# Layer norm's scaling moved from GpSimd to VectorE, with a re-ordered start, in a four-sublayer transformer kernel

## The chip, the cores and the metric

The kernel runs on one core of a Trainium2 chip. The metric is the device time of one execution in microseconds (us); lower is better. The engines of the core are TensorE (PE, matmuls; its weight loads are listed as PEld), VectorE (DVE), ScalarE (ACT), GpSimd (POOL) and SyncE (SP, which here only issues DMAs). Each engine runs its own instructions in the order in which they are written, and waits on semaphores for the others.

## The reference

x has 8 batches of 512 rows by 128 columns, float32. Four sublayers follow each other, each on a layer norm of the running x: causal attention with 16 heads of 8 columns; an RWKV channel mix; causal attention with rotary positions; the same channel mix with the same weights.

```
ln(x)  = (x - mean(x)) / sqrt(var(x) + 1e-5)            # over the 128 columns
x = x + attn_a(ln(x))      # q,k,v,o projections, 16 heads, causal softmax, scale 8**-0.5
x = x + ffn(ln(x))         # xr, xk = mixes of row t and row t-1
                           # sigmoid(xr @ W_r.T) * (relu(xk @ W_k.T)**2 @ W_v.T)
x = x + attn_b(ln(x))      # as attn_a, q and k rotated, scale 128**-0.5
x = x + ffn(ln(x))
```

## The kernel before

One attention with the channel mix behind it, for one batch, is a unit; there are 16: units 0 to 7 are the first layer (attn_a and ffn) of the eight batches, units 8 to 15 the second (attn_b and ffn). The program is written out as bodies u = -3 to 17. Body u holds the scores of unit u, and beside them the work of its neighbours: the first layer norm and the projections of unit u + 2, the splitting of the queries and keys of unit u + 1, the end of the attention of unit u - 1, and the channel mix of unit u - 2. A body has four slots s = 0 to 3, one for each group of four heads, and a slot has 12 steps i. The order on each engine is fixed by hand: for each slot and step, every engine's code lists what it does there, and waits on semaphores.

In each step PE makes a piece of scores for the row maximum (`pass1`, line 346), a piece of transposed scores for the exponential (`pass2`, line 362), and at some steps the product of probabilities and values (`times_v`, line 378). VectorE takes the maximum of each pass 1 piece (`row_max`, line 683), ScalarE the exponential of each pass 2 piece (`exps`, line 531), GpSimd masks the diagonal blocks (`mask`, line 858). Each pass has a ring of three PSUM banks, so PE can be at most three pieces ahead of VectorE or ScalarE. All other matmuls (transposes and projections) go through a single PSUM bank named `shared`; the table `ROUNDS` says at which step of which slot each is made, and for which unit (its third number is the distance to u). A round waits until the round before it has been taken out of the bank, mostly by ScalarE (`take`).

Two layer norms per unit go through `bn_stats`/`bn_aggr` on VectorE (`stats`, line 698; `mean_var`, line 706), then GpSimd: `inv_std` (line 867 adds eps, line 869 raises to the power -0.5) and `normalise` (line 878), four instructions of 128 columns, one for each 128 rows. The first norm (of x, tile `xn0`) is turned by the round `xn_t` (line 399), the second (of `x_mid`, the sum after the attention, tile `xn1`) by `fx_t` (line 443); both tiles are shown as `xn`. After `fx_t` ScalarE copies to `fx`, and `fk` (line 450) and `fr` (line 458) use it.

Queries and keys are split into three bfloat16 parts: ScalarE casts (`cast_part`, lines 606 and 609), GpSimd subtracts (`rest`, lines 908 and 910). In the second layer they are rotated first: VectorE multiplies by the cosines (`rotate_cos`, line 751), GpSimd by the sines (line 895), and adds (line 899); the first cast waits for that sum. SP writes the parts to DRAM (`send_terms`, line 276) and fetches them in the matmuls' layout (`aug`, line 286); row maxima go the same way (line 298).

At the start GpSimd sets `ident`, `ident_b`, `causal` and the value tile `v_aug`, VectorE the constant part of `aug`; the semaphore `setup` counts ten such settings, and every engine waits for all ten.

Of the kernel before, what the change touches and what calls it, by code (L numbers as in the profile page):

```python
# [55 lines left out]
    [(3, "xn_t", 2, 0), (4, "max_t", 0, 0), (9, "fx_t", -2, 0), (11, "fk", -2, 0)],  # L56
    [(3, "fr", -2, 0), (4, "max_t", 0, 1), (8, "fv", -2, 0), (11, "qproj", 2, 0)],
# [41 lines left out]
def build(nc, x_d, w_d, wf_d, mu_d, rope_d, out_d):  # L99
    with ExitStack() as ctx:  # L100
# [21 lines left out]
        spill = sb("spill", [P, 2, GH * P_LEN], BF16)  # L122
        eps_t = sb("eps_t", [P, TILES])
# [41 lines left out]
        x_in = [sem(f"x_in{i}") for i in range(3)]  # L165
        w_all_in, const_in, rope_in = sem("w_all_in"), sem("const_in"), sem("rope_in")
# [24 lines left out]
        SETUP = 10  # L191
# [47 lines left out]
        def _(sp):  # L239
# [5 lines left out]
            load_x(0, x_in[0])  # L245
# [18 lines left out]
            def send_terms(v):  # L264
# [13 lines left out]
            def fetch_terms(v, g):  # L278
# [3 lines left out]
                sp.wait_ge(terms_out, due(sp, (v + 1) * (16 * len(TERM_RUNS))))  # L282
                sp.wait_ge(p2_full, due(sp, (v - 1) * (P2_UNITS * GROUPS) + P2_UNITS * (g + 1)))
# [43 lines left out]
        def _(pe):  # L327
# [4 lines left out]
            def pass1(u, g, i):  # L332

                if not active(u):
                    return
                if i == 0:
                    pe.wait_ge(aug_in[g], due(pe, (u + 1) * 32))
# [179 lines left out]
        def _(act):  # L517
            act.wait_ge(setup, SETUP)

# [21 lines left out]
            def take(v, name, k):  # L541
# [21 lines left out]
                elif name == "vproj":  # L563
                    act.wait_ge(pv_full, due(act, (v - 1) * GROUPS))
# [46 lines left out]
            def body(u):  # L611
                for s in range(SLOTS):
                    for i in range(STEPS):
# [44 lines left out]
        def _(dve):  # L658
            dve.memset(fx[:, 0:1], 0.0).then_inc(setup, 1)
# [3 lines left out]
            for par in range(2):  # L663

                ones = slice(HALF * par + HALF // 2, HALF * (par + 1))
                dve.memset(aug[ones, 1, :, :].rearrange("p a n -> p (a n)").bitcast(F32), TWO_MINUS_ONES).then_inc(setup, 1)
            dve.wait_ge(x_in[0], 16)
# [376 lines left out]
```

## Time and profile before

| | |
|---|---|
| runs of the kernel before | 780.31, 781.04, 785.73 us; median 781.04 us |
| the profiled execution | 781.0 us, of which 779.3 us are the span of its instructions |
| PE | busy 665.1 us, 85% |
| DVE | busy 530.1 us, 68% |
| POOL | busy 499.1 us, 64% |
| ACT | busy 498.3 us, 64% |
| granted TensorE clock, mean over the span | 0.919 |

The busy times are unions over one execution. A timeline row gives the start and length in us, the engine and line, the operation, out<-in with shapes, and how many instructions it merges; in brackets stands the idle time of the engine before it and what ended it. A granted clock of 1.00 is TensorE's upper level (2.4 GHz), 0.50 its lower (1.2 GHz). Body 4 is the stretch from about 194 to 237 us, body 10 that from about 457 to 504 us; bodies 2 to 6 fill 109.55 to 320.60 us and bodies 7 to 13 320.60 to 639.71 us, counted from one first matmul of `vproj` to the next.

### The profile page before, as it was taken

The numbers are of one execution on the slowest core, as the hardware profiler recorded it, in microseconds if no ns is written. First come the engines' busy times: TensorE is split into PE (matmuls) and PEld (weight loads), VectorE is DVE, ScalarE is ACT, GpSimd is POOL, SyncE is SP. The second block draws the span as 40 slices with busy tenths as digits, with TensorE's granted clock in tenths as the row PEclk, the third lists the DMA queues.
The fourth block names the chain that finished last, engine by engine and source line by source line (L and its number), as shares of the span: only waits on it lengthen the run. The fifth ranks groups of instructions, "written<-read, shape, count | busy, mean of one in ns | idle before, by whom it ended". The sixth has DMA issues, their size and how long they took to land.

```text
span 779.3 us, 16852 instructions
## 1 busy us (share of the span) xinstructions
PE 665.1 (85%) x5440; PEld 300.7 (39%) x5440; DVE 530.1 (68%) x2427; ACT 498.3 (64%) x1073; POOL 499.1 (64%) x829
## 2 busy tenths in 40 slices
PE   2489898989898998979797997979799798989855
PEld 0123343434343444434343443434344343434333
DVE  3187785968678695959587694867769486777220
ACT  1247876877777786767576675767677586666710
POOL 7254757485857667685948768495786848554522
PEclk9999998999899999999798897979999797999975
DMA  6422313113131313223132322303232221310200
GB/s 199 141 77 70 124 43 112 55 51 116 41 106 44 123 44 124 70 94 80 43 103 70 124 70 94 77 25 124 69 124 71 94 76 46 104 42 24 83 13 13
DMA packets 52375, 62.36 MB, mean 80 GB/s; under 512 B 5056, under 2 KB 38720, under 8 KB 52160
## 3 DMA queue, kind: packets, MB, share of 16 engines
q1 hardware_dynamic: 52288, 61.30, 26.9%
q8 instruction: 43, 0.70, 0.4%
q14 instruction: 44, 0.36, 0.2%
HBM read 29.03 MB, written 27.26 MB: 72 GB/s over the span
## 4 chain that ended last, share of the span: by engine, by line
PE 52%; DVE 16%; POOL 15%; issue 6%; SPq 4%; ACT 4%; DMA 4%; POOLq 0%; ACTq 0%; DVEq 0%
PE pv L378 12%; PE p L346 10%; DVE spill L683 9%; POOL xn L878 7%; PE shared L450 7%; PE p L362 5%; PE shared L406 4%; PE shared L458 4%; SPq L298 3%; DMA aug<-nmax_t 3%; POOL rstd L869 2%; PE shared L411 2%; PE shared L443 2%; PE shared L465 2%; DVE bn L698 2%
## 5 line engine op out<-in xcount | busy, mean ns | idle before, releaser
L683 DVE CUSTOM_DVE_ANT_0 spill<-p,causal 128x128 bf16<-128x128 f32 (+3 forms) x1024 | 443.0, 485 | 183.2 <-PE p L346 180.7
L531 ACT ACTIVATE probs<-p 128x512 f32<-128x512 f32 (+2 forms) x768 | 364.3, 525 | 81.1 <-PE p L362 76.2
L346 PE MATMUL p<-aug 48*128 48x128 bf16 (+3 forms) x1024 | 242.3, 323 | 16.5 <-DMA aug<-terms 8.7
L362 PE MATMUL p<-aug 51*128 51x512 bf16 (+3 forms) x1024 | 235.4, 319 | 7.3 <-DMA aug<-nmax_t 6.3
L858 POOL TENSOR_SCALAR_AFFINE_SELECT probs<-probs 128x512 f32<-128x512 f32 x256 | 161.2, 637 | 97.4 <-ACT probs L531 97.3
L378 PE MATMUL pv<-probs,v_aug 128*32 128x512 f32 (+3 forms) x2048 | 198.0, 460 | 0.0
L346 PEld LDWEIGHTS p<-aug 48*128 48x128 bf16 x1024 | 71.6, 97 | 206.6 <-DVE rmax L683 123.4
L683 DVE DVE_READ_ACCUMULATOR2_ANT rmax<- 128x1 f32 x1024 | 84.5, 83 | 0.0
L362 PEld LDWEIGHTS p<-aug 51*128 51x128 bf16 x1024 | 72.8, 97 | 25.7 <-DMA aug<-nmax_t 10.8
L378 PEld LDWEIGHTS pv<-probs,v_aug 128*32 128x32 f32 x2048 | 41.2, 110 | 56.7 <-issue 48.1
L450 PE MATMUL shared<-fx,w_mix 128*128 128x512 f32 x64 | 52.3, 965 | 3.9 <-ACT fx L584 3.0
L918 POOL TENSOR_TENSOR x_sb<-gated,x_mid 128x512 f32<-128x512 f32 x16 | 20.6, 1286 | 50.1 <-DVE gated L759 50.1
L878 POOL TENSOR_SCALAR xn<-x_sb,mv,rstd 128x128 f32<-128x128 f32 x64 | 50.6, 803 | 1.7
L878 POOL TENSOR_SCALAR xn<-x_mid,mv,rstd 128x128 f32<-128x128 f32 x64 | 50.0, 794 | 1.7
L417 PE MATMUL shared<-ident_b,nmax_p 128*12 128x128 bf16 x256 | 25.4, 223 | 27.2 <-ACT xn_t L548 24.9
L406 PE MATMUL shared<-xn_t,w_all 128*128 128x512 f32 x64 | 40.7, 721 | 5.6 <-ACT xn_t L548 3.0
L584 ACT COPY fx<-shared 128x512 f32<-128x512 f32 x16 | 9.4, 588 | 50.8 <-PE shared L443 50.8
L575 ACT COPY nmax_t<-shared 12x512 bf16<-12x512 bf16 x64 | 36.3, 568 | 8.6 <-PE shared L417 8.5
L443 PE MATMUL shared<-ident,xn 128*128 128x128 f32 x64 | 15.1, 379 | 28.4 <-POOL xn L878 28.4
L908 POOL TENSOR_TENSOR qk_rest<-qk_rot,parts 128x512 f32<-128x512 f32 x32 | 37.0, 1158 | 3.4 <-ACT parts L606 3.4
L417 PEld LDWEIGHTS shared<-ident_b,nmax_p 128*12 128x12 bf16 x256 | 15.8, 88 | 60.1 <-POOL nmax_p L849 32.4
L867 POOL TENSOR_TENSOR ve<-mv,eps_t 128x4 f32<-128x4 f32 x32 | 6.4, 199 | 49.9 <-DVE mv L706 49.9
(65 smaller groups left out, 694.5 us busy)
## 6 DMA issues: line engine op xcount, KB each, us to landing
aug<-terms SPq DMA_DIRECT2D x128, 192.0 KB, 3.5
terms<-parts SPq DMA_DIRECT2D x32, 384.0 KB, 3.1
terms<-parts SPq DMA_DIRECT2D x32, 256.0 KB, 3.2
terms<-parts SPq DMA_DIRECT2D x32, 128.0 KB, 3.1
aug<-nmax_t SPq DMA_DIRECT2D x256, 3.0 KB
qk_sw<-qk SPq DMA_DIRECT2D x16, 256.0 KB, 3.7
x_sb<-in_x SPq DMA_DIRECT2D x8, 256.0 KB, 5.8
out<-x_sb SPq DMA_DIRECT2D x8, 256.0 KB, 3.0
```

Of the source, the lines that this page charges most:

```text
L346: last = pe.matmul(out[:, n_, :], aug[row:row + TERM_ROWS, 0, pair, qt * P:(qt + 1) * P], aug[row:row + TERM_ROWS, 1, pair, 0:length], sta ...
L362: last = pe.matmul(p2[:, i % RING, m * width:(m + 1) * width], aug[row:row + AUG_ROWS, 1, pair, kt * P:(kt + 1) * P], aug[row:row + AUG_RO ...
L378: last = pe.matmul(pv[OW * j:OW * (j + 1), kt * P:SEQ], v_operand(v, kt, g, j), probs[g % 2][:, j, P_OFF[kt]:P_OFF[kt] + SEQ - kt * P], st ...
L406: last = pe.matmul(shared[:, :], weight(v, w), xn_t[v % 2][:, :], start=True, stop=True)
L417: last = pe.transpose(shared_b[0:4 * PARTS, tile_t(t)], nmax_p[:, t, :, :, :].rearrange("p a b k -> p (a b k)"), ident_b[:, :])
L450: last = pe.matmul(shared[:, :], w_mix[:, 1, old, :], fx[:, 1 - old:1 - old + SEQ], start=(old == 0), stop=(old == 1))
L531: act.activation(dst, src, ACT.Exp).then_inc(exp_done, 1)
L575: act.copy(nmax_t[:, :], shared_b[0:4 * PARTS, 0:SEQ]).then_inc(taken[name], 1)
L683: last = dve.tensor_tensor_reduce(out=spill[:, g % 2, GH * P * (qt * (qt + 1) // 2) + j * length:GH * P * (qt * (qt + 1) // 2) + (j + 1) * ...
L858: pool.affine_select(out=blk, in_=blk, compare_op=ALU.is_ge, fill=0.0, base=0, pattern=[[0, GH], [1, P]], channel_multiplier=-1).then_inc( ...
L878: pool.tensor_scalar(xn[which][:, t * P:(t + 1) * P], x[:, t * P:(t + 1) * P], mv[which][:, t, 0:1], rstd[which][:, t:t + 1], ALU.subtract ...
L908: pool.tensor_tensor(qk_rest[:, half], qk_rot[:, half], parts[:, 0, side, :], ALU.subtract).then_inc(rest0, 1)
```

## The change

- `normalise` moves from GpSimd to VectorE, for both norms. The first norm's stands at the same step as before (slot 0, step 8); the second norm's at slot 1, step 6, behind that step's `row_max`.
- On VectorE the sum `x_mid`, its statistics and its mean and variance stand one step earlier in slot 1, and `rotate_cos` of the queries at step 1 of slot 3, where it stood at step 5.
- The round `xn_t` is made at step 2 of slot 1 (before: 3), `fr` at step 1 of slot 2 (before: 3); ScalarE's `take` of `fr` moves along. ScalarE's cast of the keys moves behind its copy of `xn_t`.
- For unit 0 alone: x comes in four transfers with a semaphore each; VectorE does the subtractions of the splitting; the settings of `aug` stand behind the mean and variance, those of `v_aug` behind `inv_std`, and `setup` counts six. ScalarE runs a one-element exponential ahead of everything.
- `send_terms` waits for the queries' parts alone before the first three transfers, and for the keys' before the last three.

```diff
 ROUNDS = [
     [(3, "vproj", 0, 0), (4, "max_t", -1, 3), (6, "attn_t", -2, 0), (10, "oproj", -2, 0)],
-    [(3, "xn_t", 2, 0), (4, "max_t", 0, 0), (9, "fx_t", -2, 0), (11, "fk", -2, 0)],
-    [(3, "fr", -2, 0), (4, "max_t", 0, 1), (8, "fv", -2, 0), (11, "qproj", 2, 0)],
+    [(2, "xn_t", 2, 0), (4, "max_t", 0, 0), (9, "fx_t", -2, 0), (11, "fk", -2, 0)],
+    [(1, "fr", -2, 0), (4, "max_t", 0, 1), (8, "fv", -2, 0), (11, "qproj", 2, 0)],
...
-            load_x(0, x_in[0])
+            for t in range(TILES):
+                sp.dma_start(x_sb[:, t * DM:(t + 1) * DM], xr[0][:, t, :]).then_inc(x_tile[t], 16)
...
-                sp.wait_ge(part0, due(sp, (v + 1) * 2))
-                sp.wait_ge(part1, due(sp, (v + 1) * 2))
-                sp.wait_ge(part2, due(sp, (v + 1) * 2))
...
-                for side, t0, n, part, step in TERM_RUNS:
+                for at, (side, t0, n, part, step) in enumerate(TERM_RUNS):
+                    if at % PARTS == 0:
+                        sp.wait_ge(part0, v * 2 + side + 1)
+                        sp.wait_ge(part1, v * 2 + side + 1)
+                        sp.wait_ge(part2, v * 2 + side + 1)
...
         def _(act):
+            act.wait_ge(warm_set, 1)
+            act.activation(warm[:, 1:2], warm[:, 0:1], ACT.Exp)
             act.wait_ge(setup, SETUP)
...
                             if i == 1:
                                 cast_part(u + 1, 0, 0)
-                                cast_part(u + 1, 0, 1)
                             if i == 2:
                                 take(u + 2, "xn_t", 0)
+                                cast_part(u + 1, 0, 1)
...
                     last = dve.bn_aggr(mv[which][:, t, :], bn[which][:, t, :])
                 last.then_inc(ln_mv[which], 1)
+                if v == 0 and which == 0:
+                    for par in range(2):
+                        ones = slice(HALF * par + HALF // 2, HALF * (par + 1))
+                        dve.memset(aug[ones, 1, :, :].rearrange("p a n -> p (a n)").bitcast(F32), TWO_MINUS_ONES).then_inc(operands_set, 1)
...
+            def normalise(v, which, x, t):
+                if not active(v):
+                    return
+                if t == 0:
+                    dve.wait_ge(ln_rstd[which], v + 1)
+                    dve.wait_ge(made["fx_t" if which else "xn_t"], v)
+                dve.tensor_scalar(xn[which][:, t * P:(t + 1) * P], x[:, t * P:(t + 1) * P], mv[which][:, t, 0:1],
+                                  rstd[which][:, t:t + 1], ALU.subtract, ALU.mult).then_inc(ln_done[which], 1)
...
+            def first_rest(v, k, side):
+                if v != 0:
+                    return
...
+                    dve.tensor_tensor(qk_rest[:, half], qk_rot[:, half], parts[:, 0, side, :], ALU.subtract).then_inc(rest0, 1)
...
+                            if i == 8:
+                                first_normalise(u + 2, 0)
...
                         if s == 1:
-                            if i == 1:
+                            if i == 0:
                                 add_attn(u - 2)
-                            if i == 2:
+                            if i == 1:
                                 stats(u - 2, 1, x_mid, 0)
...
-                            if i == 3:
+                            if i == 2:
                                 mean_var(u - 2, 1)
+                            if i == 6:
+                                normalise(u - 2, 1, x_mid, 0)
...
         def _(pool):
-            pool.memset(v_aug[:, :, :, :, :, :], 0.0).then_inc(zeroed, 1)
-            pool.wait_ge(zeroed, 4)
-            for side in range(2):
-                pool.memset(v_aug[:, :, :, :, 2 * side, DH:HW], 1.0).then_inc(setup, 1)
+            pool.wait_ge(zeroed, 3)
...
-                            if i == 8:
-                                first_normalise(u + 2, 0)
...
                                 mask(u - 1, 2, 3)
                                 inv_std(u - 2, 1)
-                                normalise(u - 2, 1, x_mid, 0)
```

GpSimd's queue in slot 0 of body 10 stood as follows, from the norm of unit 12 on (`inv_std`, `normalise`, a mask, the rotation of unit 11, a mask):

```order
L867 TENSOR_TENSOR ve<-mv,eps_t 128x4
L869 TENSOR_TENSOR rstd<-ve,mhalf 128x4
L878 TENSOR_SCALAR xn<-x_sb,mv,rstd 128x128 x4
L858 AFFINE_SELECT probs<-probs 128x4x128
L895 TENSOR_TENSOR qk_rest<-qk_sw,rope 128x1024
L899 TENSOR_TENSOR qk_rot<-qk_rot,qk_rest 128x1024
```

The same place now:

```order
L924 TENSOR_TENSOR ve<-mv,eps_t 128x4
L926 TENSOR_TENSOR rstd<-ve,mhalf 128x4
L915 AFFINE_SELECT probs<-probs 128x4x128
L942 TENSOR_TENSOR qk_rest<-qk_sw,rope 128x1024
L946 TENSOR_TENSOR qk_rot<-qk_rot,qk_rest 128x1024
```

The four instructions of the norm are gone from between the inverse deviation and the rotation; nothing else moved there.

VectorE's queue at the start of the program stood so (the settings of `aug`, then the statistics of units 0, 1 and 2):

```order
L661 MEMSET mhalf 128x4
L666 MEMSET aug 32x2048 x2
L698 BN_STATS bn<-x_sb 128x6 x4
L706 BN_AGGR mv<-bn 128x2 x4
L698 BN_STATS bn<-x_sb 128x6 x4
L706 BN_AGGR mv<-bn 128x2 x4
```

And now:

```order
L675 MEMSET mhalf 128x4
L707 BN_STATS bn<-x_sb 128x6 x4
L715 BN_AGGR mv<-bn 128x2 x4
L721 MEMSET aug 32x2048 x2
L757 TENSOR_SCALAR xn<-x_sb,mv,rstd 128x128 x4
L707 BN_STATS bn<-x_sb 128x6 x4
L715 BN_AGGR mv<-bn 128x2 x4
L757 TENSOR_SCALAR xn<-x_sb,mv,rstd 128x128 x4
L772 TENSOR_TENSOR qk_rest<-qk_rot,parts 128x512 x2
L774 TENSOR_TENSOR parts<-qk_rest,parts 128x512 x2
```

The settings of `aug` moved behind the first unit's mean and variance, and stand ahead of its normalisation in the queue; the norms and unit 0's subtractions are new in it.

## Rows read from the trace of the kernel before

**Rows 1.** Windows: length, busy PE, PEld, DVE, ACT, POOL; PEclk, DMA share, GB/s.

```profile
109.55:320.60 211.05, 195.24 (x1703) 90.85 (x1701) 160.75 (x754) 154.03 (x336) 142.02 (x251) 0.94 0.25 77
320.60:639.71 319.11, 285.62 (x2383) 128.84 (x2381) 233.61 (x1063) 217.82 (x470) 232.48 (x367) 0.91 0.29 83
639.71:684.01 44.30, 38.76 (x335) 18.02 (x333) 31.76 (x144) 29.63 (x65) 29.02 (x47) 0.88 0.31 90
684.01:779.30 95.29, 69.45 (x542) 35.44 (x540) 36.91 (x158) 43.45 (x93) 38.62 (x65) 0.84 0.11 32
```

**Rows 2.** Waits of PE: for whom; us in total, times, longest us.

```profile
PE shared L443 <- POOL xn L878: 28.4, 16, 6.9
PE shared L417 <- ACT xn_t L548: 24.9, 8, 3.5
```

**Rows 3.** Timeline of PE, body 4: start, us, line, operation; idle before and releaser.

```profile
209.79 1.12 PE L443 MATMUL shared<-ident,xn 128*128 128x128 f32 x4 [2.53 <-POOL xn L878]
...
211.75 3.75 PE L450 MATMUL shared<-fx,w_mix 128*128 128x512 f32 x4
```

**Rows 4.** Windows around that wait in body 4 (columns as in Rows 1).

```profile
206.00:209.50 3.50, 1.14 (x14) 0.39 (x14) 2.15 (x8) 1.10 (x3) 3.40 (x5) 1.00 0.01 4
209.51:216.33 6.82, 6.45 (x24) 2.79 (x28) 1.67 (x7) 2.85 (x7) 6.74 (x10) 0.50 0.22 60
```

**Rows 5.** Timeline of POOL, the same stretch of body 4.

```profile
205.47 1.03 POOL L869 TENSOR_TENSOR rstd<-ve,mhalf 128x4 f32<-128x4 f32 x1
206.61 3.13 POOL L878 TENSOR_SCALAR xn<-x_mid,mv,rstd 128x128 f32<-128x128 f32 x4
```

**Rows 6.** DVE in body 4: a window of the stretch, then one timeline row.

```profile
198.40:208.15 9.75, 8.45 (x88) 3.80 (x81) 9.60 (x47) 8.44 (x19) 7.57 (x14) 1.00 0.15 43
...
205.89 0.56 DVE L683 CUSTOM_DVE_ANT_0 spill<-p,causal 128x384 bf16<-128x384 f32 x1
```

**Rows 7.** Timelines of POOL, ACT and PE, body 10.

```profile
460.85 3.21 POOL L878 TENSOR_SCALAR xn<-x_sb,mv,rstd 128x128 f32<-128x128 f32 x4
464.02 0.64 POOL L858 TENSOR_SCALAR_AFFINE_SELECT probs<-probs 128x512 f32<-128x512 f32 x1
464.62 2.37 POOL L895 TENSOR_TENSOR qk_rest<-qk_sw,rope 128x1024 f32<-128x1024 f32 x1
467.13 2.36 POOL L899 TENSOR_TENSOR qk_rot<-qk_rot,qk_rest 128x1024 f32<-128x1024 f32 x1
...
461.55 1.75 ACT L531 ACTIVATE probs<-p 128x384 f32<-128x384 f32 x4
...
469.58 1.14 ACT L606 CAST parts<-qk_rot 128x512 bf16<-128x512 f32 x2 [3.92 <-POOL qk_rot L899]
...
471.83 0.38 PE L417 MATMUL shared<-ident_b,nmax_p 128*12 128x128 bf16 x4 [3.50 <-ACT xn_t L548]
```

**Rows 8.** DVE timelines; then L751 and L878: ns min/median/max.

```profile
19.32 0.29 DVE L807 TENSOR_SCALAR w_mix<-w_ffn,mu 128x128 f32<-128x128 f32 x1
...
461.76 0.85 DVE L751 TENSOR_TENSOR qk_rot<-qk,rope 128x512 f32<-128x512 f32 x1
...
L751 DVE TENSOR_TENSOR qk_rot<-qk,rope x16: 686/687/852, 314.2 to 644.5; 128x512 f32<-128x512 f32 x16
...
L878 POOL TENSOR_SCALAR xn<-x_sb,mv,rstd x64: 788/794/876, 9.0 to 599.6; 128x128 f32<-128x128 f32 x64
```

**Rows 9.** Timeline of the start, all engines.

```profile
3.70 1.76 DVE L666 MEMSET aug<- 32x2048 f32 x1 [0.48 <-DMA x_sb<-in_x]
...
6.10 0.87 DVE L698 BATCH_NORM_STATS2 bn<-x_sb 128x6 f32<-128x128 f32 x4 [0.63 <-POOL causal L827]
...
13.45 1.28 ACT L548 ACT_TABLE_LOAD   x1 [13.45 <-PE shared L399]
...
20.97 1.13 ACT L606 CAST parts<-qk_rot 128x512 bf16<-128x512 f32 x2
...
26.30 3.85 SPq L276 DMA_DIRECT2D terms<-parts  x6
```

More of the change, by code:

```diff
@@ L165, in build @@
         x_in = [sem(f"x_in{i}") for i in range(3)]
+        x_tile = [sem(f"x_tile{t}") for t in range(TILES)]
+        operands_set, warm_set = sem("operands_set"), sem("warm_set")
         w_all_in, const_in, rope_in = sem("w_all_in"), sem("const_in"), sem("rope_in")
@@ L282, in fetch_terms @@
                 sp.wait_ge(terms_out, due(sp, (v + 1) * (16 * len(TERM_RUNS))))
+                if v == 0 and g == 0:
+                    sp.wait_ge(operands_set, 4)
                 sp.wait_ge(p2_full, due(sp, (v - 1) * (P2_UNITS * GROUPS) + P2_UNITS * (g + 1)))
@@ L335, in pass1 @@
                     return
+                if u == 0 and g == 0 and i == 0:
+                    pe.wait_ge(operands_set, 4)
                 if i == 0:
@@ L661, in _ @@
             dve.memset(mhalf[:, :], -0.5).then_inc(setup, 1)
[L663 to L667, printed above, removed]
             dve.sem_inc(x_ready, BATCH)
@@ L711, in first_stats @@
                     return
+                if v == 0:
+                    dve.wait_ge(x_tile[t], 16)
                 if t == 0:
-                    if isinstance(v, int) and v < 3:
+                    if 0 < v < 3:
                         dve.wait_ge(x_in[v], 16 if v < 2 else 16 * (BATCH - 2))
@@ L732, in divide, with first_normalise @@
                     .then_inc(taken["onat"], 1)
+            def normalise(v, which, x, t):
[6 more added lines that the diff above has]
+                                  rstd[which][:, t:t + 1], ALU.subtract, ALU.mult).then_inc(ln_done[which], 1)
+            def first_normalise(v, t):
+                if active(v):
+                    normalise(v, 0, x_at(v), t)
+            def first_rest(v, k, side):
+                if v != 0:
+                    return
+                half = slice(side * SEQ, (side + 1) * SEQ)
+                dve.wait_ge((part0, part1)[k], due(dve, v * 2 + (side + 1)))
+                if k == 0:
+                    dve.tensor_tensor(qk_rest[:, half], qk_rot[:, half], parts[:, 0, side, :], ALU.subtract).then_inc(rest0, 1)
+                else:
+                    dve.tensor_tensor(parts[:, 2, side, :], qk_rest[:, half], parts[:, 1, side, :],
+                                       ALU.subtract).then_inc(part2, 1)
             def add_attn(v):
@@ L780, in body @@
                                 stats(u - 2, 1, x_mid, 3)
-                            if i == 3:
+                            if i == 2:
                                 mean_var(u - 2, 1)
+                            if i == 6:
+                                normalise(u - 2, 1, x_mid, 0)
+                                normalise(u - 2, 1, x_mid, 1)
+                                normalise(u - 2, 1, x_mid, 2)
+                                normalise(u - 2, 1, x_mid, 3)
+                                first_rest(u + 1, 0, 0)
+                            if i == 8:
+                                first_rest(u + 1, 0, 1)
+                            if i == 10:
+                                first_rest(u + 1, 1, 0)
                         if s == 2:
+                            if i == 0:
+                                first_rest(u + 1, 1, 1)
                             if i == 8:
@@ L786, in body @@
                         if s == 3:
+                            if i == 1:
+                                rotate_cos(u + 2, 0)
                             if i == 2:
                                 divide(u - 1, 0)
-                            if i == 5:
-                                rotate_cos(u + 2, 0)
                             if i == 7:
@@ L869, in inv_std @@
                 pool.tensor_tensor(rstd[which][:, :], ve[which][:, :], mhalf[:, :], ALU.pow).then_inc(ln_rstd[which], 1)
-            def normalise(v, which, x, t):
-                if not active(v):
-                    return
-                if t == 0:
-                    pool.wait_ge(ln_rstd[which], due(pool, v + 1))
-                    pool.wait_ge(made["xn_t" if which == 0 else "fx_t"], due(pool, v))
-                pool.tensor_scalar(xn[which][:, t * P:(t + 1) * P], x[:, t * P:(t + 1) * P], mv[which][:, t, 0:1],
-                                   rstd[which][:, t:t + 1], ALU.subtract, ALU.mult).then_inc(ln_done[which], 1)
-            def first_normalise(v, t):
-                if active(v):
-                    normalise(v, 0, x_at(v), t)
+                if v == 0 and which == 0:
+                    pool.memset(v_aug[:, :, :, :, :, :], 0.0).then_inc(zeroed, 1)
+                    pool.wait_ge(zeroed, 4)
+                    for side in range(2):
+                        pool.memset(v_aug[:, :, :, :, 2 * side, DH:HW], 1.0).then_inc(operands_set, 1)
             def rotate(v, step):
@@ L901, in rest @@
             def rest(v, k, side):
-                if not active(v):
+                if not active(v) or v == 0:
                     return
```

18 lines of the change are left out of this document (9 added, 9 removed).

## The prediction

> **What bounds the kernel now.** I read the page first, whose busy shares the table above gives. PE is busy for 85% of the span, every other engine for at most 68%, so PE's idle time and its clock are what a change can win. The windows by stage [rows 1] then split the span: bodies 2 to 6 take 211.05 us with 195.24 busy at a mean clock of 0.94, bodies 7 to 13 take 319.11 us with 285.62 busy at 0.91. So each stage loses twice, by idling and by a lowered clock.
>
> PE's waits name the first loss [rows 2]. Behind `normalise` of the second norm (the round L443) PE idled 16 times, 28.4 us; behind ScalarE's copy of `xn_t` (the round L417) 8 times, 24.9 us. Body 4 shows the first [rows 3]: PE stood 2.53 us before L443, until GpSimd had written `xn1`. GpSimd's timeline [rows 5] shows why: `rstd` ends at 206.50, and four instructions of 0.78 us follow, 3.13 us in all. The clock [rows 4] is the second loss: from 206.00 to 209.50 PE was busy 1.14 us of 3.50, and the next 6.82 us ran at a granted 0.50, the lower level; there `fk` (L450) took 3.75 us [rows 3].
>
> In the second layer GpSimd works through the first norm (3.21 us), a mask and the two halves of the rotation (2.37 and 2.36 us) [rows 7]. ScalarE's first cast waits 3.92 us for the rotation, its copy of `xn_t` stands behind the cast, and PE waits 3.50 us at L417 for the copy. 24.9 us is about seven such bodies, 7 to 13.
>
> **The change part by part.** All sums are made against the profiled execution, 781.0 us (span 779.3 and 1.7 around it), which is the median of the three runs.
>
> *The price of the norm on VectorE.* Nothing of before runs it there. The nearest rows are a scaling of the same shape with a per-row factor, 0.29 us [rows 8], so 1.16 us for four if nothing overlaps, and four `bn_stats` of the same 128 columns, 0.87 us together [rows 9]. I take 0.87, since neighbours on VectorE overlap there as they would here, and keep 0.8 and 1.2 as ends. GpSimd is relieved of 6.3 us in each full body, VectorE gets 1.75.
>
> *The second norm, bodies 2 to 6.* VectorE has no room there: it is busy 9.60 of the 9.75 us from 198.40 on [rows 6]. Its new work is therefore on the path. In body 4 the third `row_max` piece of 384 columns, behind which the norm now stands, starts at 205.89 [rows 6] and gives way at about 206.36. The first norm in slot 0 pushes that by 0.87 to 207.23; `rstd` is there by then, because the sum and the statistics stand a step earlier and ended at 206.50 even so [rows 5]. The norm ends at 208.1, and L443 starts at 208.15 where it started at 209.79 [rows 3]. PE keeps some 0.8 us of its 2.53: 1.7 us back per body, 5 x 1.7 = 8.5. The clock: in body 4 the low stretch cost half of its 6.45 busy us, 3.2 [rows 4]. I walk on from 208.15 at the upper level: transposes half of 1.12, ScalarE's copy 0.6, a piece of each pass, `fk` half of 3.75 [rows 3]; it ends at about 211.5 instead of 215.50. Of these 4.0 us 1.65 are the wait, so 2.3 of 3.2 come back; the rest goes to `row_max` and the copy, which stand close behind PE. I take two thirds for every body. In the stage 6% of 195.24 busy us, 11.7, is lost; 7.8 comes back. Together 16.3.
>
> *Bodies 7 to 13.* With the first norm off GpSimd the rotation starts up to 3.21 us earlier, but the mask between them waits for the first of the four exponentials from 461.55 on, 0.44 us each, so till 462.0; from there 0.64, 2.37 and 2.36 us and the gaps between them bring the sum to 467.55, and the cast to 467.65 where it stood at 469.58 [rows 7]. Behind it only one cast, not two (1.14 us for two), stands ahead of the copy: that is 0.57 us more. So the copy is 2.5 us earlier, and of PE's 3.50 us 1.0 is left: 7 x 2.5 = 17.5. Clock: 9% of 285.62 is 25.7 us, two thirds of it 17.1. Together 34.6. The wait at L443 in these bodies is small already: 28.4 less 6.9 and six times 2.53 leaves 6.3 over nine bodies. I count nothing for it.
>
> *Bodies 14 to 17.* Body 14 has no first norm to move; a part of its clock loss (12% of 38.76 is 4.7) comes back, 3.0. Body 15 has the wait of body 4: 3.0, a little under the 3.3 of the mean above. Body 16 is half empty: 2.3, two thirds of that, an estimate. In body 17 nothing lies beside the norm, PE stands 6.9 us [rows 2], and 3.13 becomes 0.87: 2.3. Together 10.6; the last stage's mean clock of 0.84 over 69.45 busy us [rows 1] has room for it.
>
> *The start.* The statistics began at 6.10, released by GpSimd's `causal`, while x was there by 3.70 [rows 9]. With `v_aug` set later `setup` is done early, and x decides. Four transfers cost three more issues; at 0.64 us each (3.85 for six, [rows 9]) the last lands at about 5.5, so the statistics gain about 1.4. But VectorE's queue holds the two settings of `aug` ahead of the first norm: 1.76 each with 0.48 before it, 4.5 us, under which GpSimd's `inv_std` hides. Mean and variance end at 5.9, settings at 10.4, norm at 11.3. The first transposes ended at 13.45 [rows 9] and take 1.12 like L443 [rows 3], so they started at 12.3: 1.0 won. The table load of 1.28 us, which ScalarE began only after the transposes, goes from this path to the wait for x: 1.3 won. Splitting: two casts and four GpSimd subtractions went from 20.97 to 26.30, 5.3 us. Now the second cast stands behind the transposes and copy of unit 1 (about 1.8 us), the subtractions cost 0.69 on VectorE (L751's 687 ns has the same shape and two SBUF inputs, [rows 8]), and the first three transfers leave 3.9 us, the rest 4.6 us behind the first cast: 1.3 won. Together 3.6, ends 1.5 and 5.
>
> *At nothing:* `fr` and `rotate_cos` a few steps earlier. `fr` needs ScalarE's copy of `fk`, one exponential and one copy behind `fk` (0.44 to 0.6 us each [rows 7]); two steps and `times_v` on PE cover that, and without the cover it costs up to 16 x 0.5 = 8. Bodies -1 to 1 have no `fx_t`; VectorE's 0.87 there against GpSimd's 3.2 less, from 2 slower to 2 faster.
>
> Sum: 3.6 + 16.3 + 34.6 + 10.6 = 65.1. 781.0 - 65.1 = 716.
>
> **The rivals.**
>
> *A. VectorE waits for GpSimd's port once per norm.* The trace shows that the two disturb each other: `rotate_cos` takes 687 ns, and 852 at most; the one at 461.76 overlaps the norm on GpSimd, whose longest instruction is 876 ns where 794 is the median [rows 7, 8]. So each lost 0.1 to 0.2 us, far less than a whole instruction, and I added nothing for it in the sum. If instead VectorE waits for the end of what GpSimd has in flight, the norm in slot 0 waits up to 0.64 us (mask) in the first layer and 1.9 in the second (the sine product of 2.37, begun just before), and the second norm 1.2 (`rest`, which follows `rstd` and has half the columns of the sine product): 5 x 1.8 + 7 x 3.1 + 2 = 33, giving 749. The Trainium skill, "SBUF — State Buffer", "Who interferes with whom", says that a VectorE scaling in a two-port mode and a GpSimd instruction exclude each other for a whole instruction, and that two SBUF inputs do so against GpSimd's reads. By that rule this case would hold; the 852 ns of [rows 8] speak against a whole instruction, but no row has a scaling beside a busy GpSimd.
>
> *B. Slower: the port is lost at every instruction.* VectorE's four scalings each let one GpSimd instruction through. The second norm then waits 4 x 0.9 (rest and mask by turns), 3.6 us in 15 bodies, 54 us; the first 0.64 + 2.37 + 2.36 + 0.64 = 6.0 us in 7 bodies and 0.64 in 5, 45 us. 716 + 99 = 815. It decides from 65 / 30 = 2.2 us per norm on; between A and B lies no change. For it: `rest` follows `rstd` directly. Against it: L751's 0.165 us.
>
> *C. The clock stays down.* The remaining 0.8 to 1.0 us of waiting might still let it fall in each body. If the clock's part (7.8 + 17.1) does not come back: 741. Against it: from 198.40 to 208.15 PE idled 1.30 of 9.75 us and the clock stayed at 1.00 [rows 6].
>
> *D. The start does not do what it says.* Settings ahead of the norm and four transfers eat what they save: 720, inside the forecast's range.
>
> **How the numbers follow.** A measurement of this kernel tells changes of about 1% from none. Forecast 0.62 (own range 703 to 730), with D in it; A 0.18; C 0.11; B 0.04; the lock between A and B, within 1%, 0.05. The low end is the forecast with all of the clock back (11.7 + 25.7 instead of 24.9, 12 us) and a little of the 1.0 us waits: 700. The high end takes in A and C up to 749. Left out are B, the case of no change and a little of both ends. Faster by over 1%: 0.62 + 0.18 + 0.11 = 0.91; the same 0.05; slower 0.04.
>
> **What would show it.** Right: L443's wait under 1 us in bodies 2 to 6 and L417's near 1 in bodies 7 to 13, mean clock of both stages 0.98 or more, `fk` near 2 us, ScalarE's wait for the rotation near 2. A is right if the four scalings stretch beyond 1.5 us where GpSimd is busy; C if the waits are short and `fk` still takes over 3 us; the start if the first pass 1 matmul comes 3 to 4 us earlier. The prediction is wrong if VectorE, full in slots 0 and 1, sets a pace that PE can't regain, which would show as PE waiting for `row_max` there.

## The result and the profile after

The changed kernel takes 789.48 us (median of 9 runs, 786.97 to 792.6) against 782.63 for the kernel before beside it: the ratio is 1.0089, 95% interval [1.0063, 1.0115]. It is 0.9% slower, where 716 us, 8% faster, had been forecast.

The windows by stage after, cut as in [rows 1] (length, busy time of PE, PEld, DVE, ACT, POOL, clock, DMA share, GB/s):

```profile
107.20:323.85 216.65, 198.43 (x1702) 92.22 (x1701) 180.48 (x794) 155.34 (x336) 112.64 (x211) 0.94 0.25 75
323.85:658.23 334.38, 285.56 (x2383) 128.97 (x2381) 285.83 (x1119) 216.49 (x470) 193.65 (x311) 0.89 0.28 79
658.23:702.26 44.03, 38.91 (x334) 18.07 (x333) 34.89 (x148) 29.66 (x65) 25.95 (x43) 0.88 0.33 92
702.26:787.70 85.44, 64.89 (x542) 33.34 (x540) 40.54 (x170) 43.49 (x93) 29.33 (x53) 0.90 0.13 36
```

Body 2 starts 2.35 us earlier than before; bodies 2 to 6 take 5.6 us more, bodies 7 to 13 15.3 more, body 14 0.3 less, the rest 9.85 less. That is +8.4 us, the difference of the two spans (787.7 and 779.3).
PE's waits after, where [rows 2] named GpSimd's norm and ScalarE's copy:

```profile
PE p L355 <- DVE rmax L692: 47.9, 23, 5.4
PE shared L452 <- DVE xn L757: 26.3, 15, 4.8
...
PE shared L426 <- ACT xn_t L559: 0.3, 1, 0.3
```

The 24.9 us behind `xn_t` are gone, as forecast. The 28.4 us at the second norm are still 26.3, and a new wait of 47.9 us stands before pass 1: `row_max`, queued behind the norm on VectorE, comes late. Body 10 shows why (timelines of DVE, POOL and PE, which answer to [rows 7]):

```profile
473.69 5.49 DVE L757 TENSOR_SCALAR xn<-x_sb,mv,rstd 128x128 f32<-128x128 f32 x4
...
473.64 2.34 POOL L942 TENSOR_TENSOR qk_rest<-qk_sw,rope 128x1024 f32<-128x1024 f32 x1
476.12 2.39 POOL L946 TENSOR_TENSOR qk_rot<-qk_rot,qk_rest 128x1024 f32<-128x1024 f32 x1
478.48 0.63 POOL L915 TENSOR_SCALAR_AFFINE_SELECT probs<-probs 128x512 f32<-128x512 f32 x1
...
479.94 0.37 PE L355 MATMUL p<-aug 48*128 48x128 bf16 x2 [5.43 <-DVE rmax L692]
```

The sine product starts 0.05 us before the first scaling, and the four scalings end at 479.18, just behind the third GpSimd instruction (479.11). In body 4 the second norm meets the remainders and masks (DVE, POOL and PE, for [rows 3] and [rows 5]):

```profile
207.79 2.93 DVE L757 TENSOR_SCALAR xn<-x_mid,mv,rstd 128x128 f32<-128x128 f32 x4
...
207.18 1.16 POOL L955 TENSOR_TENSOR qk_rest<-qk_rot,parts 128x512 f32<-128x512 f32 x1
208.29 0.64 POOL L915 TENSOR_SCALAR_AFFINE_SELECT probs<-probs 128x512 f32<-128x512 f32 x1
208.90 1.15 POOL L955 TENSOR_TENSOR qk_rest<-qk_rot,parts 128x512 f32<-128x512 f32 x1
210.00 0.63 POOL L915 TENSOR_SCALAR_AFFINE_SELECT probs<-probs 128x512 f32<-128x512 f32 x1
...
210.77 1.11 PE L452 MATMUL shared<-ident,xn 128*128 128x128 f32 x4 [2.10 <-DVE xn L757]
212.73 3.75 PE L459 MATMUL shared<-fx,w_mix 128*128 128x512 f32 x4
```

The wait before `fx_t` is 2.10 us (2.53 before) and `fk` behind it again takes 3.75 us, at the lower clock (a granted 0.50 from 210.77 to 216.50). Here GpSimd's four instructions follow each other without a pause, and each of the four scalings ends behind one of them. The first norm of the same body meets two masks (DVE, POOL):

```profile
199.20 1.55 DVE L757 TENSOR_SCALAR xn<-x_sb,mv,rstd 128x128 f32<-128x128 f32 x4
...
199.92 0.75 POOL L915 TENSOR_SCALAR_AFFINE_SELECT probs<-probs 128x512 f32<-128x512 f32 x1 [0.34 <-ACT probs L542]
```

One line's view of the scalings (ns min/median/max), and the first norm of unit 1, beside which GpSimd is idle:

```profile
L757 DVE TENSOR_SCALAR xn<-x_sb,mv,rstd x64: 328/462/2377, 9.4 to 621.0; 128x128 f32<-128x128 f32 x64
L757 DVE TENSOR_SCALAR xn<-x_mid,mv,rstd x64: 333/661/1206, 121.2 to 772.0; 128x128 f32<-128x128 f32 x64
...
13.56 1.11 DVE L757 TENSOR_SCALAR xn<-x_sb,mv,rstd 128x128 f32<-128x128 f32 x4 [1.47 <-POOL rstd L926]
```

Undisturbed, a scaling takes some 0.33 us and a group 1.11; the longest, 2377 ns, is as long as a rotation instruction. L942, which began first, loses nothing: 2344 ns in the mean.

### The profile page after: what moved, and what is told of

It reads as the page before. It is cut to its first block, busy times and chain, and to the rows that moved or that the text cites. A ratio compares the mean times of both kernels' runs of the same rounds, so it can differ in the third digit from the quotient of the medians.

```text
span 787.7 us, 16873 instructions
## 1 busy us (share of the span) xinstructions
PE 664.6 (84%) x5440; PEld 300.4 (38%) x5440; DVE 616.6 (78%) x2560; ACT 498.9 (63%) x1074; POOL 401.7 (51%) x697
## 4 chain that ended last, share of the span: by engine, by line
PE 61%; DVE 22%; issue 6%; ACT 4%; SPq 3%; DMA 2%; POOL 1%; POOLq 0%; ACTq 0%; DVEq 0%
PE pv L387 16%; PE p L355 12%; DVE xn L757 11%; DVE spill L692 8%; PE shared L459 6%; PE p L371 6%; PE shared L415 5%; PE shared L467 4%; SPq L305 3%; PE shared L420 2%; PE shared L435 2%; DMA aug<-nmax_t 2%; PE shared L474 2%; PE shared L426 2%; PE shared L408 1%
## 5 line engine op out<-in xcount | busy, mean ns | idle before, releaser
L355 PE MATMUL p<-aug 48*128 48x128 bf16 (+3 forms) x1024 | 240.7, 319 | 60.7 <-DVE rmax L692 47.9
L915 POOL TENSOR_SCALAR_AFFINE_SELECT probs<-probs 128x512 f32<-128x512 f32 x256 | 163.5, 644 | 127.1 <-ACT probs L542 127.0
L387 PE MATMUL pv<-probs,v_aug 128*32 128x512 f32 (+3 forms) x2048 | 200.2, 464 | 0.0
L757 DVE TENSOR_SCALAR xn<-x_sb,mv,rstd 128x128 f32<-128x128 f32 x64 | 51.1, 863 | 1.5 <-POOL rstd L926 1.5
L957 POOL TENSOR_TENSOR parts<-qk_rest,parts 128x512 bf16<-128x512 f32 x30 | 34.6, 1154 | 32.5 <-ACT parts L622 30.8
L889 POOL CAST nmax_p<-rmax 128x16 bf16<-128x16 f32 x64 | 13.5, 211 | 64.8 <-DVE rmax L692 64.8
L757 DVE TENSOR_SCALAR xn<-x_mid,mv,rstd 128x128 f32<-128x128 f32 x64 | 39.7, 681 | 3.1 <-POOL rstd L926 3.0
L467 PEld LDWEIGHTS shared<-w_mix,fx 128*128 128x128 f32 x256 | 29.8, 191 | 17.2 <-ACT k_relu L601 17.2
L452 PE MATMUL shared<-ident,xn 128*128 128x128 f32 x64 | 13.1, 338 | 26.3 <-DVE xn L757 26.3
```

The source lines that it names most:

```text
L355: last = pe.matmul(out[:, n_, :], aug[row:row + TERM_ROWS, 0, pair, qt * P:(qt + 1) * P], aug[row:row + TERM_ROWS, 1, pair, 0:length], sta ...
L387: last = pe.matmul(pv[OW * j:OW * (j + 1), kt * P:SEQ], v_operand(v, kt, g, j), probs[g % 2][:, j, P_OFF[kt]:P_OFF[kt] + SEQ - kt * P], st ...
L467: last = pe.matmul(shared[:, tile_t(t)], fx[:, at:at + P], w_mix[:, 0, old, :], start=(old == 0), stop=(old == 1))
L757: dve.tensor_scalar(xn[which][:, t * P:(t + 1) * P], x[:, t * P:(t + 1) * P], mv[which][:, t, 0:1], rstd[which][:, t:t + 1], ALU.subtract, ...
L915: pool.affine_select(out=blk, in_=blk, compare_op=ALU.is_ge, fill=0.0, base=0, pattern=[[0, GH], [1, P]], channel_multiplier=-1).then_inc( ...
L957: pool.tensor_tensor(parts[:, 2, side, :], qk_rest[:, half], parts[:, 1, side, :], ALU.subtract).then_inc(part2, 1)
```

## The experiments

**Theory (the port).** A scaling on VectorE cannot run while a GpSimd instruction of certain kinds is in flight; it ends behind that instruction. `row_max` queues behind it, PE starves and its clock falls. **Rival 1 (the places).** The moved steps, or the norm's place in VectorE's queue, delay `row_max`, whatever GpSimd does. **Rival 2 (the clock).** The waits may be short, but the clock stays down. Each median stands beside that of the kernel before in the same comparison.

**norm_back** and **norm_alone** divide the change: the first takes the changed kernel and puts the norm back on GpSimd, the second moves nothing but the norm.

```diff
 norm_back, in the changed kernel's GpSimd queue:
+                                first_normalise(u + 2, 0)
...
+                                normalise(u - 2, 1, x_mid, 0)
 norm_alone, in the old kernel's VectorE queue: the same lines at the same steps
```

> The changed kernel with its eight scalings per unit back on GpSimd; the start, the remainders of unit 0 on VectorE and the earlier steps of xn_t, fr, add_attn, the statistics, rotate_cos and the second cast stay. The theory of the port (each VectorE scaling waits for the end of the GpSimd instruction in flight, and one GpSimd instruction passes between two scalings): the whole loss goes, PE's waits for row_max fall from 47.9 us to about 5, bodies 2 to 13 return to the kernel before or better, the start keeps its 4.0 us; 770 to 780 us. The rival (the loss comes from the moved steps and their places in the queues): bodies 7 to 13 stay near 334 us and the time at 785 or above.

> The kernel before with nothing changed but the norm, which goes to VectorE at the same steps. Port: scalings of 2.3 us beside the rotation in bodies 7 to 13 and of 0.7 to 1.2 us beside the remainders, so the kernel is slower than before by about the loss in bodies 2 to 13 (5.6 + 15.3 us), less some 2 us won in body 17: 793 to 803 us. The rival (moved steps do the harm): 783 or less, and scalings of about 0.33 us.

Measured: 778.97 us, ratio 0.9928 [0.9885, 0.9971], and 812.66, ratio 1.0371 [1.0332, 1.0409]. All the rest of the change is worth 5.5 us; the norm alone costs 28.2. Half of rival 1 falls: the moved steps, taken together, do no harm. But 812.66 lies above the 803 that I had expected, and 28.2 less 5.5 isn't the 6.9 of the whole: the earlier steps are worth more with the norm on VectorE. In norm_alone bodies 2 to 6 take 221.04 us and bodies 7 to 13 347.58, together 17.6 more than in the changed kernel, and PE's wait behind the second norm is 38.1 us where it is 26.3. Which of the earlier steps does this wasn't tried.

**gpsimd_held** leaves VectorE's instructions alone and keeps GpSimd idle while they run.

```diff
 inv_std, GpSimd, at its end
+                pool.wait_ge(ln_done[which], TILES * (v + 1))
```

> The changed kernel, in which GpSimd waits behind rstd until the four scalings are done; VectorE's instructions and their order are the same. Port: each group of four takes about 1.1 us as the undisturbed ones do (0.257 us from start to start), PE's waits for row_max fall from 47.9 to under 10 us, the remainder and the rotation start one or two us later on GpSimd; 720 to 745 us. The rival (VectorE's queue or its wait for rstd is the cause, whatever GpSimd does): groups of 2.6 to 5.5 us stay and the time is 785 or above.

Measured: 744.87 us, ratio 0.95 [0.946, 0.9539]. Its scalings, its stages 2 to 6 and 7 to 13, and two of its waits:

```profile
L757 DVE TENSOR_SCALAR xn<-x_sb,mv,rstd x64: 328/342/695, 9.9 to 575.0; 128x128 f32<-128x128 f32 x64
L757 DVE TENSOR_SCALAR xn<-x_mid,mv,rstd x64: 336/341/348, 120.8 to 724.4; 128x128 f32<-128x128 f32 x64
...
107.25:302.62 195.37, 188.04 (x1702) 87.86 (x1700) 168.94 (x794) 155.97 (x336) 111.56 (x211) 1.00 0.28 83
302.62:613.38 310.76, 283.20 (x2382) 130.82 (x2380) 244.87 (x1119) 216.43 (x470) 191.77 (x311) 0.92 0.31 85
...
PE p L355 <- DVE rmax L692: 14.7, 23, 1.3
PE shared L426 <- ACT xn_t L559: 17.7, 8, 2.5
```

A wait added to GpSimd makes the kernel 44.6 us faster than the changed one: what slows VectorE is GpSimd at work beside it, and not the norm's place in VectorE's queue, which is the same; the other half of rival 1 falls. In bodies 2 to 6 the mean clock is 1.00, so rival 2 falls too. PE still waits 14.7 us for `row_max`, where under 10 had been expected. The price shows in the last row: held back, the rotation is late again and ScalarE's copy stands behind the cast that waits for it, as before [rows 7].

**rotation_pieces** and **eight_scalings** ask what sets the length of the stop: the length of GpSimd's instruction, or the number of VectorE's.

```diff
 rotation_pieces (the same for the sum)
-                    pool.tensor_tensor(qk_rest[:, :], qk_sw[:, :], rope_table(1), ALU.mult).then_inc(rope_s, 1)
+                    for c in range(0, 2 * SEQ, 256):
+                        last = pool.tensor_tensor(qk_rest[:, c:c + 256], qk_sw[:, c:c + 256], rope_table(1)[:, c:c + 256], ALU.mult)
+                    last.then_inc(rope_s, 1)
 eight_scalings, in normalise
+                for h in range(2):
+                    part = slice(t * P + h * HALF, t * P + (h + 1) * HALF)
```

> The changed kernel with GpSimd's two rotation instructions (1024 columns, 2.3 us each) written as four of 256 columns each; VectorE's instructions are the same, GpSimd's work is the same, its instructions eight in place of two. Port for the length of one GpSimd instruction: in bodies 7 to 13 each scaling waits for the end of a piece, some 0.6 us in place of 2.3, so the first norm takes 2.5 to 3.2 us in place of 5.5, PE's wait of 5.43 us falls to 2 to 3; bodies 2 to 6 stay as they are; 758 to 775 us. If VectorE is kept out for as long as GpSimd has work of any kind, or waits for the rotation for another reason: 5.4 us stay and the time is within 1% of 789.

> The changed kernel with eight scalings of 64 columns in place of four of 128 (same data). Port with one GpSimd instruction let through between two scalings: the number of scalings that meet GpSimd counts, not their length, so the second norm, behind which remainders and masks are queued, stretches from 2.6 to 3.2 us to 4 to 6 (some of the eight fall into stretches in which GpSimd has nothing to do); the first norm in bodies 7 to 13 grows little beyond 5.5, since GpSimd's queue behind the rotation and one mask is empty for a while. 800 to 830 us. Rival (a port loss in proportion to the time that the scalings run, or a loss once per norm): within 1% of 789.

Measured: rotation_pieces 767.03 us, ratio 0.979 [0.9727, 0.9853]; eight_scalings 814.03, ratio 1.0385 [1.0316, 1.0455]. Body 10 of rotation_pieces:

```profile
463.24 2.80 DVE L757 TENSOR_SCALAR xn<-x_sb,mv,rstd 128x128 f32<-128x128 f32 x4
...
463.19 2.77 POOL L943 TENSOR_TENSOR qk_rest<-qk_sw,rope 128x256 f32<-128x256 f32 x4
466.10 2.78 POOL L949 TENSOR_TENSOR qk_rot<-qk_rot,qk_rest 128x256 f32<-128x256 f32 x4
...
466.80 0.37 PE L355 MATMUL p<-aug 48*128 48x128 bf16 x2 [2.74 <-DVE rmax L692]
```

GpSimd's rotation became 0.8 us longer (5.55 for 4.73), and the norm still half as long (2.80 for 5.49): the stop lasts as long as the single instruction. The groups of eight, in body 10 with GpSimd's mask behind the rotation, and undisturbed:

```profile
484.35 6.30 DVE L759 TENSOR_SCALAR xn<-x_sb,mv,rstd 128x64 f32<-128x64 f32 x8
...
489.07 0.64 POOL L918 TENSOR_SCALAR_AFFINE_SELECT probs<-probs 128x512 f32<-128x512 f32 x1
...
790.72 1.87 DVE L759 TENSOR_SCALAR xn<-x_mid,mv,rstd 128x64 f32<-128x64 f32 x8 [1.48 <-POOL rstd L929]
```

The time is in the expected range, but not for the reason given. The undisturbed group grew from 1.11 to 1.87 us, and the one beside the rotation from 5.49 to 6.30: 0.8 us in either. By this estimate 32 norms of 0.76 us are 24.3 us, about the 24.5 that this kernel lost to the changed one; but beside the remainders the second norm went both ways, 3.59 us in body 3 (2.92 in the changed kernel) and 2.43 in body 4 (2.93), so the match is no proof. Over 4 us it took only in body 14 (4.14). The eight scalings met no more GpSimd instructions than the four, since no more stood in GpSimd's queue: in this body the last is the mask, and the scalings left over ran undisturbed behind it. Where GpSimd's instructions follow each other without a pause, about one scaling passes for each, as beside the four pieces of rotation_pieces (2.77 us, the four scalings 2.80); where GpSimd pauses, as for 0.14 us between the sine product and the sum, one gets through. What counts is how many GpSimd instructions fall into the group, and how long they are.

**two_input_form**, **accumulating_form** and **split_norm** ask which instructions shut each other out.

```diff
 two_input_form
+                dve.scalar_tensor_tensor(out=xn[which][:, t * P:(t + 1) * P], in0=x[:, t * P:(t + 1) * P],
+                                         scalar=mv[which][:, t, 0:1], in1=rstd[which][:, t:t + 1].broadcast_to([P, P]),
+                                         op0=ALU.subtract, op1=ALU.mult).then_inc(ln_done[which], 1)
 accumulating_form, in the scaling
+                                  accum_out=junk[:, t:t + 1]).then_inc(ln_done[which], 1)
 split_norm: tiles 0 and 1 stay on VectorE, GpSimd scales 2 and 3 behind inv_std
+                                normalise(u - 2, 1, x_mid, 2)
+                                normalise(u - 2, 1, x_mid, 3)
```

> The changed kernel with each scaling written with two tensor inputs, x and rstd spread over the columns, same columns, same order. Port in its narrow form (only a scaling with one tensor input shuts GpSimd out and is shut out for a whole instruction; one with two inputs loses some 0.17 us as rotate_cos did): groups of 1.0 to 1.8 us and 715 to 745 us. Port in its wide form (two inputs from SBUF are shut out as well, for the whole GpSimd instruction): pieces of 2.3 us beside the rotation stay, 780 to 795 us. The rival without a port: the same time as the changed kernel.

> The changed kernel with a sum along the columns attached to each scaling (accum_out, never read). The Trainium skill, SBUF — State Buffer, Who interferes with whom, says that a scaling that also writes out its accumulator has no two-port mode, and that VectorE with at most one SBUF input outside these modes does not meet GpSimd. By that rule: each scaling takes 0.3 to 0.45 us and its accumulator read about 0.08 us whatever GpSimd does, groups of 1.2 to 1.6 us, PE's wait for row_max under 1.5 us a body, 725 to 745 us. If any scaling on VectorE is shut out beside GpSimd's tensor instructions: pieces of 2.3 us stay, 785 to 800.

> The changed kernel with two scalings of each norm on VectorE and two on GpSimd, both behind rstd. It asks what GpSimd's own scaling does to VectorE's. If every GpSimd instruction shuts VectorE's out to its end: VectorE's pieces beside a GpSimd scaling take 0.7 to 0.9 us, the pair some 1.6 us. If GpSimd's scaling holds the port for only a part of its 0.79 us, as the 0.165 us that rotate_cos lost beside it in the kernel before suggest: 0.35 to 0.55 us. In either case VectorE is not stopped for 2.3 us unless it comes after the rotation has begun; 745 to 785 us.

Measured: two_input_form 796.3 us, ratio 1.0154 [1.012, 1.0188]; accumulating_form 725.89, ratio 0.9264 [0.9197, 0.9332]; split_norm 736.12, ratio 0.9391 [0.9316, 0.9467]. The first lies just above the 780 to 795 expected of the wide form, the last below its 745 to 785. With an accumulator attached the second operation goes into the sum: the values written are x minus the mean, without the factor rstd. (The output of the run is off by a relative 0.0612, and so is the reference's when its norm leaves that factor out.) Its time therefore says what the form costs beside GpSimd, and it is no version to keep. First-norm scalings of two_input_form and of accumulating_form:

```profile
L757 DVE SCALAR_TENSOR_TENSOR xn<-x_sb,mv,rstd x64: 337/442/2446, 9.5 to 624.0; 128x128 f32<-128x128 f32 x64
```

```profile
L758 DVE TENSOR_SCALAR_CACHE_REDUCE xn<-x_sb,mv,rstd x64: 398/402/408, 9.3 to 558.5; 128x128 f32<-128x128 f32 x64
...
107.22:305.52 198.30, 188.15 (x1703) 87.88 (x1701) 171.88 (x834) 155.42 (x336) 112.33 (x211) 1.00 0.28 82
305.52:591.44 285.92, 271.19 (x2382) 124.84 (x2380) 247.65 (x1175) 216.57 (x470) 192.93 (x311) 0.98 0.34 93
```

With two tensor inputs from SBUF the scaling is stopped as long as with one (2446 ns). With the accumulator none of 64 takes over 408 ns, though the rotation runs beside them as in the changed kernel. The Trainium skill, "SBUF — State Buffer", "Who interferes with whom", says all three: a scaling in a two-port mode and a GpSimd instruction exclude each other for the whole instruction, two SBUF inputs meet GpSimd's reads, and the form with an accumulator has no two-port mode and does not contend. These runs agree. The exclusion goes in both directions: a mask that begins during the changed kernel's scalings takes 0.75 us for 0.64 (body 4, above; 0.75 in each of bodies 2 to 6). That a scaling holds GpSimd up to its end is not shown. But they also show one kind of GpSimd instruction that stops nobody for its length, its own scaling (split_norm, body 6):

```profile
281.43 0.59 DVE L757 TENSOR_SCALAR xn<-x_mid,mv,rstd 128x128 f32<-128x128 f32 x2
...
280.97 1.63 POOL L936 TENSOR_SCALAR xn<-x_mid,mv,rstd 128x128 f32<-128x128 f32 x2
```

VectorE's two scalings lie within GpSimd's two and take 0.59 us, no longer than undisturbed ones (1.11 for four).

**act_norm** takes the norm off both, to ScalarE; **held_cast_later** (from gpsimd_held) and **act_norm_cast_later** (from act_norm) move ScalarE's first cast of slot 1 behind its copy of `xn_t`; **first_act_second_held** joins the better stage of act_norm and gpsimd_held.

```diff
 act_norm, ScalarE (nbias is minus mean times rstd, from GpSimd)
+                act.activation(xn[which][:, t * P:(t + 1) * P], x[:, t * P:(t + 1) * P], ACT.Identity,
+                               bias=nbias[which][:, t:t + 1], scale=rstd[which][:, t:t + 1]).then_inc(ln_done[which], 1)
 held_cast_later, act_norm_cast_later
-                                cast_part(u + 1, 0, 0)
                             if i == 2:
                                 take(u + 2, "xn_t", 0)
+                                cast_part(u + 1, 0, 0)
 first_act_second_held, inv_std for the second norm
+                    pool.wait_ge(ln_done[1], TILES * (v + 1))
```

> The changed kernel with the scalings on ScalarE (one activation for each 128 columns, scale rstd, bias minus mean times rstd, which two more small products on GpSimd make); VectorE has neither the norm nor a wait for it, GpSimd isn't held. Port: no engine shares one with ScalarE, so the scalings take some 0.3 us each whatever GpSimd does, PE's waits for row_max fall to about 5 us, GpSimd starts the rotation at once; the four scalings delay four exponentials by some 1.2 us. 720 to 750 us, bodies 7 to 13 shorter than the 44.5 us each of the held kernel. The rival (any engine that takes the norm into its queue at these steps delays its own stream as VectorE did): 780 or above.

> The held kernel (GpSimd waits behind rstd for the four scalings) with ScalarE's first cast moved behind its copy of xn_t, so that the copy no longer stands behind the cast that waits for the rotation. The loss left in the held kernel's bodies 7 to 13 is PE's wait of 2.5 us behind xn_t and the 3.4 to 6.8 us at the lower clock that follow it: with it gone 4 us for each of the seven bodies, 710 to 725 us. If the casts' later place delays the operands of the next unit instead: 740 to 760.

> The kernel with the norm on ScalarE, with ScalarE's first cast moved behind its copy of xn_t, as in held_cast_later. In act_norm PE still waits 1.0 us behind that copy in each of bodies 7 to 13, and the first cast 2.1 us at most for the rotation. If the copy stands only behind the cast: these seven waits go, 7 us less than act_norm, 718 to 724 us. If the copy is held by something else or the later casts hold up the next unit: 726 to 735.

> The changed kernel with the first norm on ScalarE as in act_norm (GpSimd goes straight on to the rotation) and the second on VectorE with GpSimd held behind rstd as in gpsimd_held. Neither of the two meets a busy GpSimd, so by the port theory the better stage of each is had: bodies 2 to 6 at 39.0 to 39.5 us (gpsimd_held 39.0, act_norm 39.5), bodies 7 to 13 at 40.0 to 41.0 (act_norm 41.0), 715 to 728 us. If the held GpSimd makes the remainders and masks late in bodies 7 to 13: 730 to 740.

Measured: act_norm 728.04 us (720.76 to 733.79), ratio 0.9264 [0.9178, 0.9349]; held_cast_later 732.64, ratio 0.9354 [0.9295, 0.9414]; act_norm_cast_later 736.74, ratio 0.94 [0.9341, 0.9459]; first_act_second_held 709.04 (705.69 to 716.66), ratio 0.9044 [0.9006, 0.9083], below the 715 to 728 expected.

ScalarE's four scalings take 1.64 us wherever they stand: nothing on GpSimd stops ScalarE. The cast's place is a miss twice. In held_cast_later the wait did not go but changed its cause:

```profile
PE shared L426 <- POOL nmax_p L905: 16.8, 8, 2.4
PE shared L426 <- ACT xn_t L559: 0.3, 1, 0.3
```

Held GpSimd, not only the cast, was late there; 12.2 us were won on gpsimd_held, not the 20 to 35 expected. In act_norm_cast_later that wait went from `xn_t` to GpSimd's maxima as well (8.2 us), and the time came out higher, though the two intervals just overlap: bodies 2 to 6 take 207.53 us at a clock of 0.96 against act_norm's 199.53 at 0.99. PE's waits for the second norm there are the same in both (4.0 us); its waits for ScalarE's exponentials are 6.2 us in ten for 4.4 in five. Whether these lowered the clock stays open. The best version, by stage (2 to 6, 7 to 13, 14, the rest):

```profile
106.42:299.91 193.49, 187.19 (x1702) 88.41 (x1701) 165.19 (x774) 160.50 (x356) 112.99 (x221) 1.00 0.28 84
299.91:580.73 280.82, 264.63 (x2382) 123.63 (x2380) 236.84 (x1091) 225.43 (x498) 194.66 (x325) 1.00 0.34 94
580.73:620.15 39.42, 35.65 (x334) 16.86 (x332) 32.46 (x148) 29.58 (x65) 25.84 (x43) 1.00 0.35 102
620.15:708.00 87.85, 67.88 (x542) 35.77 (x540) 39.88 (x170) 43.50 (x93) 29.30 (x53) 0.85 0.13 35
```

From body 2 to body 14 TensorE is at its upper level. It beats both kernels, the one before by 9.6%.

## Why the prediction was wrong

**The step that failed** is the price of the norm on VectorE, "I take 0.87", with nothing for GpSimd. The groups took 5.49 and about 2.6 us in body 10, 1.55 and 2.93 in body 4. The sign that the prediction named for its being wrong came with it: PE waiting for `row_max`, 47.9 us. The argument behind the price was the 852 ns of `rotate_cos` beside GpSimd [rows 8], read as speaking against a stop for a whole instruction. But its neighbour there was GpSimd's scaling, the kind that split_norm shows to stop nobody; the scalings were to stand beside remainders, masks and the rotation, of which [rows 8] said nothing. The prediction noted itself that no row had a scaling beside a busy GpSimd, and still put nothing into the sum; a second look at the same row would have asked which instruction stood beside it. The trace of before also has the other order, in body 14 (DVE, POOL):

```profile
644.51 0.69 DVE L751 TENSOR_TENSOR qk_rot<-qk,rope 128x512 f32<-128x512 f32 x1
...
644.86 0.83 POOL L858 TENSOR_SCALAR_AFFINE_SELECT probs<-probs 128x512 f32<-128x512 f32 x1 [3.45 <-ACT probs L531]
```

There `rotate_cos` began first and lost nothing, and the mask took 0.83 us for 0.64: an instruction of another kind, and another loss. Even undisturbed, 1.11 us was nearer to the upper end of 1.2 than to the 0.87 taken from `bn_stats`.

**Rivals.** The mechanism is that of A and B. B's rule, one GpSimd instruction for each scaling, is about what the rows show where GpSimd does not pause; its waits were too long. It had 6.0 us of waiting for the first norm in bodies 7 to 13 and 3.6 for the second; against 1.11 undisturbed they were 4.4 and at most 1.8 in these bodies and in 2 to 6. Over all 32 norms the scalings took 55 us more than undisturbed, where B had 99, so the time came out below its 815. That it lies above 716 + 55 fits the clock, of which nothing came back (0.94 and 0.89); this remainder was not taken apart. B, at 0.04, and "between A and B", at 0.05, deserved most of the chance; the rule that carried them was weighed against one row of the wrong kind. C falls: where the waits are gone the clock is back.

**The other terms held.** *Start:* pass 1 begins at 32.80 where it began at 36.7, 3.9 us won for 3.6 forecast; 1.6 of them are lost again before body 2, within the 2 us that the forecast left open for bodies -1 to 1. *The wait behind `xn_t`* went from 24.9 to 0.3 us. *The end:* 9.85 us from body 15 on, where about 7.6 of the 10.6 stood; body 14, put at 3.0, gave 0.3, and 4.9 where no engine is stopped (39.42 us in first_act_second_held for 44.30). *Bodies 2 to 13:* without the stop they are what the sum said. The forecast has 211.05 - 16.3 = 194.75 us for bodies 2 to 6 and 319.11 - 34.6 = 284.5 for 7 to 13; accumulating_form, VectorE unstopped and GpSimd free, has 198.30 and 285.92, and its whole time of 725.89 is near the 716, although its values are not the norm's. The clock term of two thirds was cautious: gpsimd_held has it all back in bodies 2 to 6, and first_act_second_held in every body from 2 to 14.

**At nothing:** `fr` and `rotate_cos` earlier did no harm that shows (norm_back, all moved steps together, is 5.5 us faster than before).

## What to carry to other kernels

Before work moves to VectorE, look up what GpSimd will be doing at that moment, instruction by instruction: a scaling of 0.33 us became one of 2.4 beside a long tensor instruction, with everything queued behind it. A measured small disturbance counts only for the pair of instructions that it was measured on. Where the two must meet, let GpSimd wait (44.6 us here), cut its instructions short (22.5 us), give the work to ScalarE, or use a form that does not meet GpSimd (the one tried here wrote other values).

## What the runs showed of the hardware

- VectorE lost far more: its scalings ran to 2377 ns, while GpSimd's L942, begun just before them, took 2344 in the mean (2.37 us in [rows 7]). GpSimd's loss is small where a scaling of 0.33 us is under way first: a mask takes 0.75 us for 0.64.
- GpSimd's scaling stops neither of VectorE's forms for its length of 0.8 us: 0.59 us for two scalings within it, and 0.165 us lost by `rotate_cos`. Why it differs from GpSimd's masks and tensor products was not tried.
- A mask that starts during `rotate_cos` gets longer too, 0.83 us for 0.63 (changed kernel, body 10):

```profile
472.48 0.69 DVE L794 TENSOR_TENSOR qk_rot<-qk,rope 128x512 f32<-128x512 f32 x1
...
472.83 0.83 POOL L915 TENSOR_SCALAR_AFFINE_SELECT probs<-probs 128x512 f32<-128x512 f32 x1 [1.40 <-ACT probs L542]
```
